# Softmax division moved from the probability tiles to the context of a head pair; high queries written straight into their buffer

### What does this kernel compute?

```python
def reference(...):
    x = L0_attn_hidden_states                      # 8 x 512 x 128
    xn = _layernorm(x, axis=-1)
    ...
    q = (xn @ Wq).reshape(B, S, H, dh)             # H = 16, dh = 64; k and v likewise
    scores = jnp.einsum('bqhd,bkhd->bhqk', q, k) * scale + position_bias
    probs = jax.nn.softmax(scores, axis=-1)
    ctx = jnp.einsum('bhqk,bkhd->bqhd', probs, v).reshape(B, S, H * dh)
    attn_output = ctx @ Wo
    ...
    return x + attn_output + ffn(xn)
```

### Which lines change?

The tiles of exponentials are no longer divided. Per head pair DVE takes one reciprocal of the eight rows of sums and spreads it over 64 columns per head; PE transposes the four spread tiles into projection bank 0 (`turn_shares`), ACT copies them out (`copy_shares`), and DVE's copy of the context becomes a multiply by them. Sums now have a buffer per pair. A memset of the running-extreme column stands where the reciprocal of each tile stood. ACT writes the high queries by two half-height activations into `q_high`, where DVE makes one copy per head in place of two; the buffer `q_own` goes. Bank 0 is waited for by its other users; `turn_tokens` and the two steps behind it come one tile later. Some prologue buffers move into memory that is free then.

```diff
             def double_queries(p, parity, a):
...
-                w.tensor_copy(q_high[half_of(0), parity, a, :], q_own[half_of(a), :])
-                last = w.tensor_copy(q_high[half_of(1), parity, a, :], q_own[half_of(a), :])
+                last = w.tensor_copy(q_high[half_of(1 - a), parity, a, :], q_high[half_of(a), parity, a, :])
...
             def context(p, parity):
...
-                w.tensor_copy(ctxT[:, parity, :], ctx_bank[:, :]).then_inc(ctx_ready, 1)
-
-            def normalise(n, m):
-
-                slot = m % 8
-                dve.wait_ge(inverted, cnt(n + 1))
-                tile = probs[:, m // QT % 2, m % QT, :]
-                w.tensor_scalar(tile, tile, rsum[:, slot:slot + 1], None, ALU.mult).then_inc(normed, 1)
-
-            def invert(n, m):
-                slot = m % 8
-                dve.wait_ge(exped, cnt(n + 1))
-                w.reciprocal(rsum[:, slot:slot + 1], psums[:, slot:slot + 1]).then_inc(inverted, 1)
+                dve.wait_ge(shares_ready, cnt(p + 1))
+                w.tensor_tensor(ctxT[:, parity, :], ctx_bank[:, :], shares[:, :], ALU.mult).then_inc(ctx_ready, 1)
+
+            def invert(p, parity):
+                dve.wait_ge(exped, cnt(2 * QT * (p + 1)))
+                w.reciprocal(rsum[:, parity, :, :], psums[:, parity, :, :]).then_inc(inverted, 1)
+                dve.wait_ge(inverted, cnt(p + 1))
+                dve.wait_ge(shares_turned, cnt(p))
+                w.tensor_copy(spread[:, :, :, :], rsum[:, parity, :, :].unsqueeze(3).broadcast_to([P, QT, 2, DH])).then_inc(spread_ready, 1)
...
-                    if lag:
-                        invert(n - 2, (m - 2) % SCORES)
-                    else:
-                        w.memset(rsum[:, m - 2:m - 1] if m < 1 else rsum[:, 7:8], 1.0)
-
+                    w.memset(zmin[:, (m + 4) % 8:(m + 4) % 8 + 1], 0.0)
                     w.tensor_tensor_reduce(out=probs[:, u % 2, qt, :], in0=score_bank[qt % 2][:, :],
...
-                    if lag:
-                        normalise(n - 2, (m - 2) % SCORES)
+                    if u % 2 == 0 and qt == 1 and (u >= 2 or not first):
+                        invert(HP * i + u // 2 - 1, (u // 2 - 1) % 2)
...
             def close_phase(i, early):
-                for m in (SCORES - 2, SCORES - 1):
-                    invert(SCORES * i + m, m)
-                    normalise(SCORES * i + m, m)
+                invert(HP * (i + 1) - 1, 1)
...
-            def high_queries(p):
+            def high_queries(p, parity):
                 act.wait_ge(q_projected, cnt(p + 1))
-                act.wait_ge(q_ready, cnt(p))
-                a_.activation(reversed_rows(q_own[:, :]), tiles(proj_bank[0][:, :]), ACT.Copy, scale=-SCALE).then_inc(q_high_ready, 1)
+                act.wait_ge(scored, cnt(2 * QT * (p - 1)))
+                for a in range(2):
+                    own = half_of(a)
+                    last = a_.activation(reversed_rows(q_high[own, parity, a, :]), tiles(proj_bank[0][own, :]), ACT.Copy, scale=-SCALE)
+                last.then_inc(q_high_ready, 1)
...
+            def copy_shares(p):
+                act.wait_ge(shares_turned, cnt(p + 1))
+                act.wait_ge(ctx_ready, cnt(p))
+                a_.copy(shares[:, :], proj_bank[0][:, :]).then_inc(shares_ready, 1)
...
+                    if u % 2 == 1 and qt == 1 and (u >= 3 or not first):
+                        copy_shares(HP * i + u // 2 - 1)
                     if u < H - 2 or not last:
                         p, parity = HP * i + u // 2 + 1, (u // 2 + 1) % 2
                         if (u % 2, qt) == (0, 1):
-                            high_queries(p)
+                            high_queries(p, parity)
...
+            def turn_shares(p, parity, queries, v_act):
+                pe.wait_ge(spread_ready, cnt(p + 1))
+                pe.wait_ge(q_low_ready, cnt(queries))
+                pe.wait_ge(v_by_act, cnt(v_act))
+                for t in range(QT):
+                    last = T.transpose(proj_bank[0][:, t * P:(t + 1) * P], spread[:, t, :, :].rearrange("p a d -> p (a d)"), mirror[:, :])
+                last.then_inc(shares_turned, 1)
...
             def turn_probs(i, m):
...
-                pe.wait_ge(normed, cnt(n + 1))
+                pe.wait_ge(exped, cnt(n + 1))
                 pe.wait_ge(pT_ready, cnt(n - 1))
...
+                    if u % 2 == 1 and qt == 1 and (u >= 3 or not first):
+                        turn_shares(HP * i + u // 2 - 1, (u // 2 - 1) % 2, HP * i + u // 2 + (1 if last and u == H - 1 else 2), by_act)
...
                             if bank_no == 0:
                                 pe.wait_ge(q_low_ready, cnt(HP * i + u // 2 + 2))
                                 pe.wait_ge(v_by_act, cnt(by_act))
+                                pe.wait_ge(shares_ready, cnt(HP * i + u // 2 - (1 if qt == 0 else 0)))
```

More of the change, by code:

```diff
@@ L94, in attention_moe @@
         xnT = sb("xnT", [D, 2, S], F32R)
-        q_own = sb("q_own", [P, S], F32R)
         q_high = sb("q_high", [P, 2, 2, S], F32R)
@@ L111, in attention_moe @@
         zmin = sb("zmin", [P, 8])
-        psums = sb("psums", [P, 8])
-        rsum = sb("rsum", [P, 8])
+        psums = sb("psums", [P, 2, QT, 2])
+        rsum = sb("rsum", [P, 2, QT, 2])
+        shares = sb("shares", [P, S])
+        spread = sb("spread", [P, QT, 2, DH])
         xin = sb("xin", [P, QT, D])
@@ L170, in attention_moe @@
             ("first_b", E, F32), ("last_tile", E, F32))}
[L171 to L174, removed]
+        stats = xs[:, :, :].rearrange("p t d -> p (t d)")[:, 0:NT * 6].rearrange("p (t k) -> p t k", k=6)
+        mv = xs[:, :, :].rearrange("p t d -> p (t d)")[:, NT * 6:NT * 8].rearrange("p (t k) -> p t k", k=2)
+        top_at = shares[:, 0:NT * TOP].rearrange("p (t k) -> p t k", k=TOP)
+        slot_f = shares[:, NT * TOP:2 * NT * TOP].rearrange("p (t k) -> p t k", k=TOP)
         expert_id = sb("expert_id", [P, E])
-        expert_int = sb("expert_int", [P, E], I32)
+        expert_int = shares[:, 2 * NT * TOP:2 * NT * TOP + E].bitcast(I32)
         tile_int = sb("tile_int", [P, 1], I32)
@@ L203, in attention_moe @@
             "q_projected", "q_high_ready", "q_low_ready", "q_ready", "k_projected", "k_high_ready", "k_ready"))
-        scored, shifted, exped, inverted, normed, turned, pT_ready = map(sem, ("scored", "shifted", "exped", "inverted", "normed", "turned", "pT_ready"))
+        scored, shifted, exped, turned, pT_ready = map(sem, ("scored", "shifted", "exped", "turned", "pT_ready"))
         attended, ctx_ready, mixed, att_ready, att_turned, o_ready = map(sem, ("attended", "ctx_ready", "mixed", "att_ready", "att_turned", "o_ready"))
+        shares_turned, shares_ready, spread_ready, inverted = sem("shares_turned"), sem("shares_ready"), sem("spread_ready"), sem("inverted")
         dispatch_loaded, slots_copied, dispatched = map(sem, ("dispatch_loaded", "slots_copied", "dispatched"))
@@ L460, in _ @@
             w = nc.vector
-            head_start(dve, [v_by_dve, xnT_ready, q_low_ready, q_ready, k_ready, shifted, inverted, normed, ctx_ready, att_ready, o_ready, we_ready, ye_ready])
+            head_start(dve, [v_by_dve, xnT_ready, q_low_ready, q_ready, k_ready, shifted, inverted, spread_ready, ctx_ready, att_ready, o_ready, we_ready, ye_ready])
             steps = [0]
@@ L478, in low_queries @@
                     last = w.scalar_tensor_tensor(reversed_rows(q_low[own, parity, a, :]), tiles(proj_bank[0][own, :]), -SCALE,
-                                                  reversed_rows(q_own[own, :].bitcast(F32)), ALU.mult, ALU.subtract)
+                                                  reversed_rows(q_high[own, parity, a, :].bitcast(F32)), ALU.mult, ALU.subtract)
                 last.then_inc(q_low_ready, 1)
@@ L541, in attend @@
                     u, qt, n = m // QT, m % QT, SCORES * i + m
-                    lag = not first or m >= 2
                     dve.wait_ge(scored, cnt(n + 1))
                     dve.wait_ge(turned, cnt(n - 2 * QT + 1))
-                    if lag:
-                        invert(n - 2, (m - 2) % SCORES)
-                    else:
-                        w.memset(rsum[:, m - 2:m - 1] if m < 1 else rsum[:, 7:8], 1.0)
+                    w.memset(zmin[:, (m + 4) % 8:(m + 4) % 8 + 1], 0.0)
                     w.tensor_tensor_reduce(out=probs[:, u % 2, qt, :], in0=score_bank[qt % 2][:, :],
@@ L574, in attend @@
                         finish(i - 1, early)
-                    if not last and (u, qt) == (H - 3, 2):
+                    if not last and (u, qt) == (H - 3, 3):
                         low_tokens(i + 1)
             def close_phase(i, early):
-                for m in (SCORES - 2, SCORES - 1):
-                    invert(SCORES * i + m, m)
-                    normalise(SCORES * i + m, m)
+                invert(HP * (i + 1) - 1, 1)
                 for hp in (HP - 2, HP - 1):
@@ L728, in _ @@
             head_start(act, [out_stored, *ye_stored], 16 * FREE)
```

(26 more changed lines are left out.)

### What does the profiler show before the change?

The page is one execution under the profiler, slowest core; times in us unless marked ns, Lnnn a source line. Parts: engine busy times, 40 slices in busy tenths (PEclk is TensorE's granted clock), DMA queues, the critical chain, the costliest instruction groups (busy, mean ns, idle before and its releaser), DMA issues.

```text
span 1230.4 us, 24167 instructions
## 1 busy us (share of the span) xinstructions
PE 1133.9 (92%) x6713; PEld 756.0 (61%) x6713; DVE 1089.3 (89%) x3107; ACT 854.2 (69%) x1971; POOL 326.0 (26%) x356
## 2 busy tenths in 40 slices
PE   4728999999979988999999999999999999999998
PEld 2425666666658965556666666666666666666664
DVE  7898999999945579999999899998999899999995
ACT  1527777777746676677777776777777767776775
POOL 1321656643001147780150007000610042002000
PEclk9869999999999999999999999999999999999999
DMA  5936111211057731110110001000200010000000
GB/s 163 319 130 242 51 52 49 65 46 52 1 190 207 212 104 48 48 49 9 29 43 2 2 19 52 1 1 1 60 11 1 1 52 20 0 1 21 1 2 9
DMA packets 68074, 72.70 MB, mean 59 GB/s; under 512 B 6466, under 2 KB 55905, under 8 KB 67713
## 3 DMA queue, kind: packets, MB, share of 16 engines
q1 hardware_dynamic: 39392, 38.10, 9.6%
q0 software_dynamic: 8224, 19.41, 5.1%
q10 hardware_dynamic: 20352, 14.04, 3.5%
HBM read 41.60 MB, written 29.93 MB: 58 GB/s over the span
## 4 chain that ended last, share of the span: by engine, by line
PE 63%; DVE 18%; issue 8%; ACT 4%; DVEq 3%; DMA 1%; SPq 1%; ACTq 0%; POOL 0%
PE bank L961 16%; PE bank L948 15%; PE bank L997 10%; PE bank L998 7%; DVE arena L505 4%; PE bank L972 3%; PE bank L920 2%; PE bank L922 2%; DVEq L708 2%; PE bank L921 2%; ACT arena L767 2%; DVE keys L492 2%; ACT arena L750 1%; DVE q_low L478 1%; DVE q_high L486 1%
## 5 line engine op out<-in xcount | busy, mean ns | idle before, releaser
L767 ACT ACTIVATE arena<-arena,zmin 128x512 f32<-128x512 f32 x512 | 370.0, 723 | 264.2 <-DVE zmin L550 262.1
L550 DVE CUSTOM_DVE_ANT_0 arena<-bank,strip 128x512 f32<-128x512 f32 x512 | 345.6, 675 | 4.6 <-issue 2.1
L948 PE MATMUL bank<-mirror,arena 128*128 128x128 f32 x2048 | 311.4, 275 | 24.2 <-ACT arena L750 11.0
L948 PEld LDWEIGHTS bank<-mirror,arena 128*128 128x128 f32 x2048 | 242.0, 140 | 131.5 <-issue 67.6
L750 ACT COPY arena<-bank 128x512 f32<-128x512 f32 x512 | 291.4, 570 | 2.5 <-PE bank L948 1.2
L961 PE MATMUL bank<-arena 128*64 128x256 f32 x2048 | 277.1, 392 | 0.0
L505 DVE TENSOR_SCALAR arena<-arena,rsum 128x512 f32<-128x512 f32 x512 | 273.7, 535 | 0.1
L997 PE MATMUL bank<-keys,q_high 128*128 128x512 f32 x512 | 256.8, 502 | 6.2 <-DVE zmin L550 6.1
L998 PE MATMUL bank<-keys,q_low 128*128 128x512 f32 x512 | 202.3, 395 | 0.0
L961 PEld LDWEIGHTS bank<-arena 128*64 128x64 f32 x2048 | 124.9, 136 | 82.5 <-issue 42.7
L997 PEld LDWEIGHTS bank<-keys,q_high 128*128 128x128 f32 x512 | 96.6, 189 | 120.8 <-issue 93.0
(11 more groups left out here) (177 smaller groups left out, 1221.1 us busy)
## 6 DMA issues: line engine op xcount, KB each, us to landing
expert_slots<-picked SPq DMA_DIRECT2D x16, 512.0 KB, 5.1
picked<-expert_slots SPq DMA_DIRECT2D x32, 256.0 KB, 2.9
expert_outputs<-arena ACTq DMA_DIRECT2D x32, 256.0 KB, 3.2
strip<-bias_by_position SPq DMA_DIRECT2D x16, 448.0 KB, 6.3
xr<-normalised POOLq DMA_DIRECT2D x16, 256.0 KB, 3.3
arena<-in_expert_rows_dram ACTq DMA_DIRECT2D x1, 2056.0 KB, 10.2
arena<-_attn_hidden_states_dram SPq DMA_DIRECT2D x8, 256.0 KB, 4.3
normalised<-arena SPq DMA_DIRECT2D x2, 1024.0 KB, 5.8
```

The lines of the kernel that those rows point to most:

```text
L550: w.tensor_tensor_reduce(out=probs[:, u % 2, qt, :], in0=score_bank[qt % 2][:, :], in1=strip[:, u, (QT - 1 - qt) * P:(QT - 1 - qt) * P + S ...
L767: a_.activation(tile, tile, ACT.Exp, bias=zmin[:, m % 8:m % 8 + 1], scale=-1.0, accum_out=psums[:, m % 8:m % 8 + 1]).then_inc(exped, 1)
L948: last = T.transpose(turn_bank[qt % 2][:, kt * P:(kt + 1) * P], probs[:, u % 2, qt, kt * P:(kt + 1) * P], mirror[:, :])
```

### How long did it take before?

| what | value |
|---|---|
| time, median of 3 runs | 1233.66 us (1232.77 to 1233.87) |
| the profiled execution: its time, and its span | 1231.91 us, 1230.4 us |
| busy share of the span | PE 92%, PEld 61%, DVE 89%, ACT 69%, POOL 26% |
| chain that ended last, by engine | PE 63%, DVE 18%, issue 8%, ACT 4% |
| the same by line | L961 16%, L948 15%, L997 10%, L998 7%, L505 4%, L492 2% |
| busy time and mean of DVE's division, L505 (x512) | 273.7 us, 535 ns |
| busy time and mean of DVE's reciprocal, L510 (x512) | 82.3 us, 161 ns |

### What did the forecast say?

PE was taken to bound the attention, with DVE close behind. Terms: -45 (PE's standing still) + 28 (transposes) + 17 (bank 0 wait) + 5 (standing still left) = +5 us, so 1238 us, range 1213 to 1257.

### Faster or slower?

Run time went up by 2.8%.

| | before | after |
|---|---|---|
| time, median | 1233.22 us (1230.98 to 1233.87) | 1267.03 us (1265.28 to 1268.7) |
| ratio, 95% interval | | 1.0277 (1.0258 to 1.0297) |
| span of the profiled execution | 1230.4 us | 1265.7 us |
| PE, PEld, DVE, ACT busy | 92%, 61%, 89%, 69% | 91%, 63%, 65%, 74% |

The account below looks back on a forecast made before the run.

Parts of the forecast that it names:

- Freed DVE: Attention, 64 head pairs: PE stands still for others, DVE above all, about 0.7 us per pair; at best 45 us return.
- Four more transposes per head pair: On PE, per head pair: four added transposes cost 0.44 us, 28 us in all.
- The wait for ACT's copy of the values out of bank 0: Turning of the shares, three pairs of a phase: PE waits 0.7 us with latency, 24 times, 17 us.
- 3.2 us: ACT's copy of values ends 3.2 us behind the scores: bias step 0.68, exponential 0.72, three copies of 0.58.
- two half-microsecond steps: On ACT, per head pair: two added steps of half a microsecond, next to bursts of its own.
- a rest of 5 us: Part of the old 45 us of PE's standing still that was left in place because ACT gains steps: 5 us.
- The forecast's sentence for the other side: ACT runs early enough that bank 0's wait and the rest vanish; 28 us against 45: 1216 us; faster had 0.40.

### Why was the prediction wrong?

The forecast was 1238 us, slightly slower, and 1257 us at most; the kernel took 1267 us. The direction was right, and the size was not. The direction was not luck: with only the wait that the forecast had named, for values in bank 0, and the high queries written as before the change, the kernel took 1244.88 us, still slower than before.

- **The main cause of the measured outcome** is two waits for ACT that the change brings in, about 40 us together. With the shares turned in the keys' bank two tiles later, where no copy of values stands in the way, and the high queries again staged (written by one activation into a buffer of their own, then copied by DVE), the division still being on the context, the kernel took 1226.6 us, 0.66% less than the kernel before (ratio 0.9934, 0.9911 to 0.9957) and 40.4 us less than the changed one. So the moved division pays a little by itself; the loss is in where the shares were turned and how the queries were written.
- **Freed DVE, forecast to return at best 45 us and all but 5 of it:** the step held. The kernel before with the division left out, its reciprocals kept and nothing paid for it took 1196.13 us, 37.7 us less.
- **Four more transposes per head pair, forecast at 0.44 us and 28 us in all:** right in a pair in which no values are projected, too much for the whole kernel. With one of the four left in place, such a pair went from 15.45 to 15.11 us, 0.11 us a transpose, 0.45 us for four; the whole kernel fell by 13.6 us for three, less than the 22 us that 64 such pairs make, as the pair in which PE waits longest for ACT gained nothing. In the kernel before, where DVE still divided, eight transposes in place of four cost some 8 us (17.8 us measured, 10.0 of them PE's waits at the turn of the loop over phases): the price of the same work depends on who sets the pace.
- **The wait for ACT's copy of the values out of bank 0, forecast at 0.7 us, 24 times, 17 us:** the mechanism was right and the size too small. PE waited 27.2 us, 22 times: some 1.5 us in the second head of a phase (the attention of one batch item), 2.0 in the fourth and 0.4 in the sixth. With the shares in the other bank, two tiles later, the kernel took 1241.45 us, 25.6 us less than changed, and that kernel paid 5.7 us in waits at the turn of the loop, where the changed one paid 0.8. The forecast let the bias step begin when the scores were done (and added its terms to 3.2 us, which are 3.14); in the trace DVE comes late to it in these heads. In one fourth head the scores of the first tile were done at about 741.0 us, and the bias step began at 742.79, after DVE had summed an output (0.69 us); the exponential began at 743.52, and PE stood 1.94 us. In three phases the granted clock then fell to 0.50 (1.2 GHz) for some 3 us.
- **The step that failed is the second part of the change**, the high queries, which the forecast priced only as one of "two half-microsecond steps" on ACT inside a rest of 5 us. With the queries staged as before, the changed kernel took 1244.88 us: this part alone cost 22.1 us. It cost 8.1 us even in the kernel before (1241.94 us). Two activations over 64 partitions take 591 ns each where one over 128 took 597 ns, so ACT's step doubled; DVE waits for both before the low queries (63.8 us in all, 12.8 before), the next bias step and the next exponential start late, and PE waits for ACT's copies of transposes (17.8 us in 48 waits, 6.2 us in 13 with staging). The saved copies were DVE time, of which the changed kernel had plenty.

The Trainium skill, "ScalarE: Activation LUTs", section "What ACT_TABLE_LOAD costs", says that an ACTIVATE with immediate scale and bias takes 186 ns and 0.833 ns per element of a lane. By that both heights come to 612 ns at 512 elements, an estimate; the trace, with 591 and 597 ns, lies within 4% of it.

The sum, in measured parts: from 1233 us, freeing DVE takes it to 1196; the division on the context, without the two waits, brings it to 1227 (transposes, ACT's copy of the shares, and 7.5 us at the loop's turn, where the changed kernel has 0.8); the two waits bring it to 1267. The forecast's sentence for the other side, 1216 us if the waits vanish, named the right condition.

What stays open: how much of the 31 us between 1196 and 1227 is transposes and how much ACT's copy of the shares was read from pair lengths and not tried alone. Whether the other bank or the later tile takes the first wait away was not parted. Nor was it tried whether the second cost lies in ACT's longer step itself or in DVE's waiting for both halves; the path from ACT over DVE back to PE is read from the trace.

### What carries over to other kernels?

When work is taken off one of two engines that share the pace, a third can become part of it, as ACT did here: look up, for each step that is added, which buffer it needs, who empties that buffer last, and what that engine has to do first in its own order. An activation over half the partitions took as long here as one over all (591 and 597 ns), so the split doubled the time until DVE might start; the copies it saved on DVE, which had room, did not pay for that (22.1 us lost). A shared bank passes one user's delay to the other: put the new step where the bank has been empty for a tile (25.6 us here).

### What did the runs show of the hardware that was not expected?

Where the program of PE grew, it could stand at the turns of the loop over phases, up to 3.4 us a time, and the kernels that did so loaded more instructions. The instruction queue q8 of the kernel before, of the changed one, of the changed one with staged queries, of the kernel before with four transposes made twice per pair, and of the changed kernel with both waits undone (packets, MB, share of 16 engines):

```profile
q8 instruction: 34, 0.56, 0.2%
```

```profile
q8 instruction: 45, 0.74, 0.2%
```

```profile
q8 instruction: 54, 0.88, 0.3%
```

```profile
q8 instruction: 62, 1.02, 0.4%
```

```profile
q8 instruction: 63, 1.03, 0.3%
```

PE's waits there go with them: none, one (0.8 us), two (2.3 us in all), three (10.0 us) and three (7.5 us). The kernel with one transpose of the shares in place of four has 62 packets and three waits (3.0 us), the one with the shares in the keys' bank 63 and three (5.7 us). The turn itself, from the timeline of the kernel with both waits undone:

```profile
951.13 1.08 PE L970 MATMUL bank<-arena 128*64 128x256 f32 x8
...
952.39 0.58 ACT L748 COPY shares<-bank 128x512 f32<-128x512 f32 x1
954.76 0.29 PEld L1006 LDWEIGHTS bank<-keys,q_high 128*128 128x128 f32 x1 [3.00 <-issue]
954.76 0.79 PE L1006 MATMUL bank<-keys,q_high 128*128 128x512 f32 x1 [2.54 <-issue]
```

PE has nothing to wait for that the profile shows, and starts 2.54 us late. The times of the packets part the turns even within one kernel: nine kernels have 27 turns between passes, and around 15 of them q8 moved three packets. At these 15 the last tile of the pass took 0.9 to 3.5 us longer than the last tile of a phase of the same kernel without them; at the other 12 it took no longer. The changed kernel had one of the 15, the one with staged queries two. With 738 matmuls in a pass (the kernel before, and two others) no turn had loads; with 746 or 770 some or all had. That the loads cause the wait is still an inference from their coming together; no run changed the length of the program alone. The Trainium skill, "Advanced Engine Details and Errata", section "Sequencer and Instruction Queues", subsection "ISA Cache", gives TensorE 128 KB of instruction cache in lines of 16 KB, 256 instructions; the packets of q8 are that size here (0.56 MB in 34).
